# First stage of a fused two-layer kernel: SP issue order, psum banks of the shared FFN, and places of weight splits, statistics and transposes moved

## The chip, the cores and the metric

One core of one Trainium2 chip runs the whole program. The time is device microseconds of one execution. Before the change three runs took 1861.59, 1862.48 and 1869.21 us, median 1862.48. The profiled execution is the one of 1861.59 us; its span, from the first to the last instruction, is 1859.9 us. Engines: PE multiplies matrices, DVE is the vector engine, ACT the scalar engine, POOL a third elementwise engine that also issues DMAs, SP issues DMAs only.

## The reference, cut to what matters

Four residual steps over `x` of 4 x 512 x 512. The first two are computed in the stage that the change touches:

```
x = x + xattn0(ctx_512, layernorm(x))     # x is blended with a top-k sparse matrix A made from ctx
x = x + ffn0(layernorm(x))                # top-2 of 8 experts, plus a shared expert of width 704:
                                          #   hs = silu(xf @ sw1.T) * (xf @ sw3.T);  y += hs @ sw2.T
x = x + xattn1(layernorm(x), ctx_512)     # low-rank attention, 16 heads
x = x + ffn1(layernorm(x))
```

Step one, for one batch: `sim` = Q K^T of 512 x 512, the 153 largest of each row are kept, `A = sigmoid(sim) * kept`, and x becomes a blend of layernorm(x) and (A + A^T)/2. The third step's weights are folded once, head by head, from its given factors.

## The kernel before, in words

`stage_first` is a loop over four blocks b = 0..3, one batch of 512 tokens each, written out engine by engine; nothing reorders it. Each engine runs its own list of instructions in order, and semaphores (`s_...`) tie the lists together. In block b three jobs are interleaved:

- **The top-k of block b**, on DVE: four rounds `probed` and one `recounted` (L749, L779) count how many of `sim` lie over a guessed threshold, then `eights`, `picked`, `masked` and the blend into x.
- **Four heads h = 4b..4b+3 of the folding.** PE does `folded(h)` (L1036; its last matmul is L1046, which writes psT) and `folded_query(h)` (L1048). ACT does `prepared(h)` (L533), which splits off the high halves into `st_q`, `st_v`, `st_k`; DVE does `folded_low(h)` (L695), which writes the low halves. SP loads the factors: `load_folded` (L374) may only issue when PE's `folded` of the head before is done (`s_vps`), `load_kr` (L385) when `folded_low` of the head before is done (`s_plo`). After two heads `store_pair` (L389) writes the staging tiles to memory with three DMAs; `prepared` of the next even head waits until they have landed (`s_wst`, L539). `folded(h+1)` on PE waits for `folded_low(h)`.
- **The shared FFN of the block before**, f = b-1, in six pieces p. PE does `gate(f,p)` and `up(f,p)`, 12 matmuls each, and later `down(f,t)` for four token tiles. ACT does `silu(f,p)` on the gate, DVE `hidden(f,p)` (silu times up), ACT and DVE split the product. The width 704 is 5 x 128 + 64; piece 1 (`MIX`) carries the last 64 gate rows and the last 64 up rows in one matmul group. Before the change it went to the psum tile psU[1]; all other gates go to the single tile psG, and ups to psU[p % 2].

On DVE the order around piece 1 is: `probed(b,0)`, `probed(b,1)`, `hidden(f,0)`, `folded_low(4b)`, `probed(b,2)`, `hidden(f,1)` (L670). On PE it is `gate(f,0)`, `folded(4b)`, `up(f,0)`, `folded_query(4b)`, `gate(f,1)`, `gate(f,2)`, `folded(4b+1)`, `up(f,2)`, and so on.

At the end of a block DVE takes the statistics of the new x, ACT takes a root, DVE inverts it and makes `shift2` (L915), ACT `normed` (L564) writes normalized rows, PE transposes them, ACT `high` and DVE `low` (L838) write the 16-bit halves `xT`, and `scores` and `gate(f,0)` of the next block need all four of them. The statistics of the next block (`x_stats` L711, `sim_stats`, `factors`) are interleaved there.

The shared weights arrive in six raw pieces, each split by ACT (`piece`, L498) and DVE (`low_piece`, L690); pieces 4 and 5 are the down weights.

After block 3 DVE makes the places of the tokens in the experts (L934 to L1010), which need `scores` of block 3 and two small matmuls (L1206) that stand behind `gate(3,1)` on PE. POOL then scatters the rows with 32 indirect DMAs (L489), and the next stage begins when they have landed.

Of the kernel before, what the change touches and what calls it, by code (L numbers as in the profile page):

```python
# [11 lines left out]
P = 128  # L12
B, S, D = 4, 512, 512
KD = D // P
# [231 lines left out]
def stage_first(nc, keep, d, scratch, e_raw, s_eraw):  # L246
# [10 lines left out]
    def place_of(j):  # L257
        return j + (j >= MIX)

    with ExitStack() as ctx:  # L260
# [112 lines left out]
        def _(sp):  # L373
# [47 lines left out]
            for h in range(H):  # L421
                b, hh = h // NT, h % NT
                if hh == 0 and b >= 1 and b + 1 < B:
                    load_ctx(b + 1)
                if h % 2 == 0 and h >= 2:
                    store_pair(h // 2 - 1)
                if h + 1 < H:
                    load_folded(h + 1)
                if h + 1 < H:
                    load_query(h + 1)  # L430
                if hh == 1 and 1 <= b and b + 1 < B:
                    load_x(b + 1, s_x)
# [61 lines left out]
        def _(a):  # L494
# [50 lines left out]
            def silu(f, p):  # L545
                if f < 0:
                    return
                a.wait_ge(s_g, 6 * f + p + 1)
                low_of(a, f, p - 3)
                q = slice(0, sw.REST) if p == MIX else slice(0, P)  # L550
                nc.scalar.activation(sg[p % 3][q, :], (psU[p % 2] if p == MIX else psG)[q, :], ACT.Silu, scale=1.0 / SC).then_inc(s_silu, 1)
# [43 lines left out]
            for b in range(B):  # L595
# [11 lines left out]
                if b == 1:  # L607
                    piece(4)
                hidden(f, 0)
                if b == 1:  # L610
                    piece(5)
# [19 lines left out]
                wc_out(h + 2)  # L631
                silu(f, 4)
# [6 lines left out]
                hidden(f, 5)  # L639
                a.wait_ge(s_var, b + 1)  # L640
                nc.scalar.activation(std2[:, :], mv2[:, :, 1], ACT.Sqrt, bias=keep.eps[:, 0:1]).then_inc(s_std, 1)
                normed(b)
                for n in range(NT):
                    high(b, n)
                    if more and n == 1:
                        deviations(b + 1)
# [15 lines left out]
        def _(v):  # L662
            def hidden(f, p):

                if f < 0:
                    return
                v.wait_ge(s_silu, 6 * f + p + 1)
                if p == MIX:
                    r = sw.REST
                    nc.vector.scalar_tensor_tensor(sg[p % 3][0:r, :], psU[p % 2][r:P, :], 1.0 / SC, sg[p % 3][0:r, :],  # L670
                                                   ALU.mult, ALU.mult).then_inc(s_h32, 1)
                else:
                    n = 5 * f + full(p)
                    v.wait_ge(s_u, n + 1)
                    nc.vector.scalar_tensor_tensor(sg[p % 3][:, :], psU[p % 2][:, :], 1.0 / SC, sg[p % 3][:, :],
                                                   ALU.mult, ALU.mult).then_inc(s_h32, 1)
# [176 lines left out]
            for b in range(B):  # L853
# [9 lines left out]
                if b == 1:  # L863
                    low_piece(4)
                probed(b, 2)
                if b == 1:
                    low_piece(5)
# [13 lines left out]
                hidden_low(f, 2)  # L881
                eights(b, (2, 3))
# [27 lines left out]
                last.then_inc(s_var, 1)  # L910
                take(f, 1)
# [5 lines left out]
                if b + 1 < B:  # L917
                    v.wait_ge(s_x, 16 * (b + 1))
                    x_stats(b + 1)
                low(b, 0)  # L920
                low(b, 1)
                if b + 1 < B:
                    sim_stats(b + 1)
                take(f, 2)
                low(b, 2)
                low(b, 3)
# [3 lines left out]
                take(f, 3)  # L930
# [90 lines left out]
        def _(pe):  # L1021
# [76 lines left out]
            def gate(f, p):  # L1098
                if f < 0:
                    return  # L1100
                if f == 0 and p == 0:
                    pe.wait_ge(s_slo, 4)
                    pe.wait_ge(s_mix, 1)
                pe.wait_ge(s_lo, 4 * f + 4)
                if p == MIX:
                    upto(pe, s_h32, 6 * f + p - 1)
                else:
                    upto(pe, s_silu, 6 * f + p - (p == MIX + 1))
                w = sw.mixed[:, :, :, :] if p == MIX else sw.up[0][:, :, :, full(p) * P:(full(p) + 1) * P]
                split_matmuls(nc, (psU[p % 2] if p == MIX else psG)[:, :],  # L1110
                              [(lambda hl, k=k: w[:, hl, k, :], lambda hl, k=k: xT[f % 2][:, k, hl, :])
                               for k in range(KD)]).then_inc(s_g, 1)

            def up(f, p):
# [3 lines left out]
                upto(pe, s_h32, 6 * f + p - 1)  # L1118
                w = sw.up[1][:, :, :, j * P:(j + 1) * P]
                split_matmuls(nc, psU[p % 2][:, :], [(lambda hl, k=k: w[:, hl, k, :], lambda hl, k=k: xT[f % 2][:, k, hl, :])  # L1120
                                                     for k in range(KD)]).then_inc(s_u, 1)

            def down(f, t):
# [7 lines left out]
                if f == 0 and t == 0:  # L1131
                    pe.wait_ge(s_slo, 6)
# [20 lines left out]
            for b in range(B):  # L1153
# [1129 lines left out]
```

## Time and profile before

| | |
|---|---|
| median of 3 runs | 1862.48 us |
| profiled execution | 1861.59 us, span 1859.9 us |
| PE busy | 1680.8 us, 90% |
| DVE busy | 1080.5 us, 58% |
| ACT busy | 696.9 us, 37% |
| mean granted TensorE clock | 0.953 |
| end of POOL's scatter (end of the first stage's work) | about 360 us |

The slices of the page show two regions in which PE is not full: the first 100 us and the change from the first to the second stage. The first stage is about 365 us of the 1860. In it PE and DVE are both busy for most of the time, so what counts there is which of the two waits for the other, and where. A timeline row gives start, duration, engine, line, operation, output and inputs, and in brackets how long its engine was idle before it and who ended that.

### The profile page before, as it was taken

The page shows a single profiled execution, that of the slowest core. Times are in us where ns is not written, and L with a number is a line of the kernel's source. Part 1 is how long each engine was busy: PE and PEld are TensorE (multiplying, and loading weights), DVE is VectorE, ACT ScalarE, POOL GpSimd, SP SyncE. Part 2 cuts the span into 40 slices and gives each one's busy share as a digit, 9 for nine tenths or more (in the row PEclk, how much of TensorE's full clock was granted, in tenths as well). Part 3 has the DMA queues.
Part 4 walks back from the last instruction along what each step waited for, and adds up shares of the span by engine and source line. Part 5 has one row for each costly group of instructions (what it writes and reads, how often), then busy time and mean ns, then how long its engine had stood idle before and what let it go on. Part 6 is the DMA issues. An engine that isn't in the chain of part 4 may idle for free. (4 is left out here: it accounts for less than half of the span.)

```text
span 1859.9 us, 28904 instructions
## 1 busy us (share of the span) xinstructions
PE 1680.8 (90%) x10260; PEld 835.4 (45%) x10261; DVE 1080.5 (58%) x2353; ACT 696.9 (37%) x1412; POOL 459.0 (25%) x523
## 2 busy tenths in 40 slices
PE   5598898499999547999999999999799999999999
PEld 2344444256566323444444444444344444444444
DVE  6888886122222248878888887777574333334332
ACT  5334333023222236666666666666331111111000
POOL 3000001577777514234223322222000000000000
PEclk8599999789999869999999999999899999999999
DMA  6353550555545450001000000000211000000001
GB/s 197 100 172 109 173 178 32 191 177 168 176 164 179 155 181 24 1 13 35 1 1 24 24 1 1 1 1 1 93 44 46 23 23 23 24 0 1 1 34 57
DMA packets 68426, 132.61 MB, mean 71 GB/s; under 512 B 15184, under 2 KB 25808, under 8 KB 66768
## 3 DMA queue, kind: packets, MB, share of 16 engines
q1 hardware_dynamic: 52976, 80.12, 13.0%
q0 software_dynamic: 11616, 43.52, 7.1%
q10 hardware_dynamic: 3712, 7.34, 1.1%
q8 instruction: 76, 1.25, 0.3%
q14 instruction: 46, 0.38, 0.1%
HBM read 88.75 MB, written 42.21 MB: 70 GB/s over the span
## 5 line engine op out<-in xcount | busy, mean ns | idle before, releaser
L1895 POOL TENSOR_SCALAR p<-p,rinv 128x512 f32<-128x512 f32 x256 | 184.4, 732 | 433.0 <-DVE rinv L2108 433.0
L2038 ACT ACTIVATE p<-psS,nmx 128x512 f32<-128x512 f32 x256 | 173.8, 683 | 137.5 <-DVE nmx L2112 137.4
L2117 DVE TENSOR_TENSOR pT<-psT,pT 128x512 f16<-128x512 f32 x256 | 174.9, 684 | 49.8 <-ACT pT L2031 49.8
L1598 ACT ACTIVATE f_silu<-f_psG 128x512 f32<-128x512 f32 x64 | 38.2, 597 | 396.9 <-PE f_psU L155 396.9
L1647 DVE SCALAR_TENSOR_TENSOR f_silu<-f_psU,f_silu 128x512 f32<-128x512 f32 x64 | 44.3, 692 | 217.3 <-ACT f_silu L1598 217.3
L2031 ACT ACTIVATE pT<-psT 128x512 f16<-128x512 f32 x256 | 138.9, 594 | 82.5 <-PE psT L1938 79.9
L2112 DVE TENSOR_REDUCE nmx<-psS 128x1 f32<-128x512 f32 x256 | 163.8, 681 | 3.9 <-PE psS L1924 1.9
L1911 PE MATMUL psQK<-xT_later,wqc 128*128 128x512 f16 x384 | 97.0, 390 | 14.7 <-DVE K L2093 14.7
L1938 PE MATMUL psT<-ident,p 64*128 64x64 f32 x2048 | 91.9, 230 | 17.1 <-DVE pT L2117 17.0
L1924 PE MATMUL psS<-K,Q 64*128 64x512 f16 x768 | 105.8, 381 | 1.0 <-ACT p L2038 1.0
L1938 PEld LDWEIGHTS psT<-ident,p 64*128 64x128 f32 x2048 | 75.2, 139 | 69.2 <-issue 60.8
L153 PE MATMUL f_psG<-xT_later,f_w 128*128 128x512 f16 x256 | 97.7, 382 | 8.9 <-DVE xT_later L133 8.9
L1961 PE MATMUL psO<-wvo,cx 128*128 128x512 f16 x256 | 97.1, 379 | 1.9 <-DVE cx L2099 1.9
L153 PE MATMUL psC<-pT,kvs 128*128 128x512 f16 x256 | 97.7, 382 | 0.0
L154 PE MATMUL f_psG<-xT_later,f_w 128*128 128x512 f16 x256 | 97.7, 382 | 0.0
L155 PE MATMUL f_psG<-xT_later,f_w 128*128 128x512 f16 x256 | 97.5, 381 | 0.0
L154 PE MATMUL psC<-pT,kvs 128*128 128x512 f16 x256 | 97.0, 379 | 0.0
L155 PE MATMUL psC<-pT,kvs 128*128 128x512 f16 x256 | 97.0, 379 | 0.0
L1962 PE MATMUL psO<-wvo,cx 128*128 128x512 f16 x256 | 97.0, 379 | 0.0
L1963 PE MATMUL psO<-wvo,cx 128*128 128x512 f16 x256 | 97.0, 379 | 0.0
L153 PE MATMUL f_psU<-xT_later,f_w 128*128 128x512 f16 x256 | 97.0, 379 | 0.0
L154 PE MATMUL f_psU<-xT_later,f_w 128*128 128x512 f16 x256 | 97.0, 379 | 0.0
(313 smaller groups left out, 3570.2 us busy)
## 6 DMA issues: line engine op xcount, KB each, us to landing
e_raw<-in_w_e POOLq DMA_DIRECT2D x19, 768.0 KB, 4.7
f_raw<-in_w SPq DMA_DIRECT2D x12, 1024.0 KB, 4.8
expert_inputs<-zeros SPq DMA_DIRECT2D x8, 1280.0 KB, 5.9
e_x<-expert_inputs SPq DMA_DIRECT2D x39, 256.0 KB, 2.9
expert_outputs<-e_y SPq DMA_DIRECT2D x39, 256.0 KB, 2.1
x<-in_x SPq DMA_DIRECT2D x4, 1024.0 KB, 6.2
r_wo<-in_woT SPq DMA_DIRECT2D x16, 256.0 KB, 3.2
r_wq<-in_wq SPq DMA_DIRECT2D x16, 256.0 KB, 2.9
```

Source lines behind the costliest of these rows:

```text
L153: nc.tensor.matmul(out, lhs(0), rhs(0), start=i == 0, stop=False)
L154: nc.tensor.matmul(out, lhs(0), rhs(1), start=False, stop=False)
L155: last = nc.tensor.matmul(out, lhs(1), rhs(0), start=False, stop=i == n - 1)
L1895: nc.gpsimd.tensor_scalar(p32[n % 2][h][:, :], p32[n % 2][h][:, :], rinv[:, n % 2, h:h + 1], 1.0, ALU.mult, ALU.mult).then_inc(s_norm, 1)
L1911: last = nc.tensor.matmul(psQK[:, :], *all_mm[i], start=i == 0, stop=i == len(all_mm) - 1)
L1924: last = nc.tensor.matmul(psS[h][:, :], Q[p % 2][rows, i, t * P:(t + 1) * P], K[p % 2][rows, j, :], start=(i, j) == (0, 0), stop=(i, j) == ...
L1938: last = nc.tensor.transpose(psT[part][:, (h * NT + l) * R:(h * NT + l + 1) * R], p32[n % 2][h][rows, l * P:(l + 1) * P], keep.ident[rows, ...
L1961: nc.tensor.matmul(psO[t % 2][:, :], cs(0), ws(0), start=k == 0, stop=False)
L2031: nc.scalar.activation(half_of(n, part, 0), turned_half(part), ACT.Copy).then_inc(s_thi, 1)
L2038: nc.scalar.activation(p32[i][h][:, :], psS[h][:, :], ACT.Exp, bias=nmx[:, i, h:h + 1], accum_out=rsum[:, i, h:h + 1]).then_inc(s_exp, 1)
L2112: nc.vector.tensor_reduce(nmx[:, n % 2, h:h + 1], psS[h][:, :], AX.X, ALU.max, negate=True).then_inc(s_max, 1)
L2117: nc.vector.tensor_tensor(half_of(n, part, 1), turned_half(part), half_of(n, part, 0), ALU.subtract).then_inc(s_tlo, 1)
```

## The change

Nothing is computed differently. What moves:

- SP: in the loop over heads `load_folded(h+1)` stands ahead of `store_pair`.
- Piece 1 of the shared FFN goes to psG, not to psU[1]. `gate(f,2)` then waits for `hidden(f,1)` on DVE, which reads psG's upper half; `gate(f,1)` waits for `silu(f,0)`. The five ups alternate over the two psU tiles among themselves, and wait for the `hidden` two ups before.
- Pieces 4 and 5 of the shared weights are split in block 0 instead of block 1, and PE's wait for them moves from `down(0,0)` to `gate(0,0)`.
- DVE: `x_stats(b+1)` stands ahead of the wait for the root; `sim_stats`, `factors` and `first_guess` of the next block ahead of the four `low`. ACT: `deviations` ahead of the four `high`.
- PE: `down(f,2)` stands ahead of the first two transposes, `down(f,3)` ahead of the last two.

```
 SP, loop over heads
+                if h + 1 < H:
+                    load_folded(h + 1)
                 if h % 2 == 0 and h >= 2:
                     store_pair(h // 2 - 1)
-                if h + 1 < H:
-                    load_folded(h + 1)
                 if h + 1 < H:
                     load_query(h + 1)
...
 ACT, silu
-                nc.scalar.activation(sg[p % 3][q, :], (psU[p % 2] if p == MIX else psG)[q, :], ACT.Silu, scale=1.0 / SC).then_inc(s_silu, 1)
+                nc.scalar.activation(sg[p % 3][q, :], psG[q, :], ACT.Silu, scale=1.0 / SC).then_inc(s_silu, 1)
...
 ACT, loop over blocks
-                if b == 1:
-                    piece(4)
                 hidden(f, 0)
-                if b == 1:
-                    piece(5)
...
                 wc_out(h + 2)
+                if b == 0:
+                    piece(4)
                 silu(f, 4)
...
                 hidden(f, 5)
+                if b == 0:
+                    piece(5)
                 a.wait_ge(s_var, b + 1)
...
                 normed(b)
+                if more:
+                    deviations(b + 1)
                 for n in range(NT):
                     high(b, n)
-                    if more and n == 1:
-                        deviations(b + 1)
...
 DVE, loop over blocks
                 folded_low(h)
-                if b == 1:
-                    low_piece(4)
                 probed(b, 2)
-                if b == 1:
-                    low_piece(5)
                 hidden(f, 1)
...
                 hidden_low(f, 2)
+                if b == 0:
+                    low_piece(4)
                 eights(b, (2, 3))
...
                 last.then_inc(s_var, 1)
+                if b == 0:
+                    low_piece(5)
+                if b + 1 < B:
+                    v.wait_ge(s_x, 16 * (b + 1))
+                    x_stats(b + 1)
                 take(f, 1)
                 v.wait_ge(s_std, b + 1)
...
                 if b + 1 < B:
-                    v.wait_ge(s_x, 16 * (b + 1))
-                    x_stats(b + 1)
-                low(b, 0)
-                low(b, 1)
-                if b + 1 < B:
                     sim_stats(b + 1)
                 take(f, 2)
-                low(b, 2)
-                low(b, 3)
                 if b + 1 < B:
                     factors(b + 1)
                     first_guess(b + 1)
-                take(f, 3)
+                for n in range(NT):
+                    low(b, n)
+                    if n == 1:
+                        take(f, 3)
...
 PE, gate
                 if f == 0 and p == 0:
-                    pe.wait_ge(s_slo, 4)
+                    pe.wait_ge(s_slo, 6)
...
-                if p == MIX:
-                    upto(pe, s_h32, 6 * f + p - 1)
-                else:
-                    upto(pe, s_silu, 6 * f + p - (p == MIX + 1))
+                upto(pe, s_silu, 6 * f + p)
+                if p == MIX + 1:
+                    pe.wait_ge(s_h32, 6 * f + p)
...
 PE, up
-                upto(pe, s_h32, 6 * f + p - 1)
+                n = 5 * f + j
+                if n >= 2:
+                    pe.wait_ge(s_h32, 6 * ((n - 2) // 5) + place_of((n - 2) % 5) + 1)
...
 PE, loop over blocks
                 down(f, 1)
+                down(f, 2)
                 normed(b, 0)
                 normed(b, 1)
-                down(f, 2)
+                down(f, 3)
                 normed(b, 2)
                 normed(b, 3)
-                down(f, 3)
```

On SP, at the first step that stores a pair (the same piece comes at each of the seven such steps), L376 to L379 are `load_folded` and L391 to L394 `store_pair`:

```order
 L383 DMA r_wq<-in_wq 128x512 [waits prep_wq_in_psum]
 L387 DMA r_kr<-in_wkr 128x64 [waits prep_lo]
-L391 DMA wqc_scratch<-st_q 128x1024 [waits prep_lo]
-L392 DMA wvo_scratch<-st_v 128x2x1024
-L394 DMA wkr_scratch<-st_k 128x256
 L376 DMA r_kcq<-in_kcqT 128x3x128 [waits prep_vo_in_psum]
 L377 DMA r_qr<-in_wqr 128x3x64
 L378 DMA r_kckv<-in_kckv 128x128
 L379 DMA r_wo<-in_woT 128x512
+L391 DMA wqc_scratch<-st_q 128x1024 [waits prep_lo]
+L392 DMA wvo_scratch<-st_v 128x2x1024
+L394 DMA wkr_scratch<-st_k 128x256
```

The three stores now stand behind a load that waits for PE's `folded` of the current head (`prep_vo_in_psum`).

On PE in block 1, between the mixed piece `gate(0,1)` (tile s_mixed) and `gate(0,2)` (tile s_w), the kernel before has:

```order
L153 MATMUL f_psU<-xT_0,s_mixed 128x512
L154 MATMUL f_psU<-xT_0,s_mixed 128x512
L155 MATMUL f_psU<-xT_0,s_mixed 128x512
L153 MATMUL f_psG<-xT_0,s_w 128x512 [waits shared_silu,ln1_lo]
L154 MATMUL f_psG<-xT_0,s_w 128x512
```

and the changed kernel:

```order
L153 MATMUL f_psG<-xT_0,s_mixed 128x512
L154 MATMUL f_psG<-xT_0,s_mixed 128x512
L155 MATMUL f_psG<-xT_0,s_mixed 128x512
L153 MATMUL f_psG<-xT_0,s_w 128x512 [waits shared_h32,shared_silu,ln1_lo]
L154 MATMUL f_psG<-xT_0,s_w 128x512
```

The order stays; `gate(0,2)` has a new wait, `shared_h32`, the semaphore of `hidden`.

On DVE at the end of block 0, from the statistics of the new x (BN_AGGR mv) on, the kernel before has:

```order
L909 BN_AGGR mv<-st 128x2 x4
L913 RECIPROCAL rstd<-std 128x4
L915 SCALAR_TENSOR_TENSOR shift<-mv,rstd 128x4
L713 BN_STATS st<-x 128x6 x4
L840 TENSOR_TENSOR xT_0<-f_psT,xT_0 128x4x128 x2
L718 BN_STATS st<-sim 128x6 x4
```

and the changed kernel:

```order
L907 BN_AGGR mv<-st 128x2 x4
L693 SCALAR_TENSOR_TENSOR s_w<-A_then_rows,s_w 128x1536
L713 BN_STATS st<-x 128x6 x4
L916 RECIPROCAL rstd<-std 128x4
L918 SCALAR_TENSOR_TENSOR shift<-mv,rstd 128x4
L718 BN_STATS st<-sim 128x6 x4
```

A weight split (L693, block 0 only) and the four statistics of the next x now stand between the statistics and `shift2`, and the `low` (L840) come later.

## Rows read from the trace of the kernel before

**Rows 1.** Busy time in block 2; columns: each engine, PEclk, DMA share, GB/s

```profile
161.64:232.43 70.79, 65.50 (x365) 34.79 (x362) 59.45 (x186) 29.75 (x55) 0.00 (x0) 0.98 0.51 166
```

**Rows 2.** PE in block 2, timeline; start, duration, engine, line, operation, [idle before]

```profile
165.24 1.08 PE L1046 MATMUL f_psT<-r_wo,r_kckv 128*128 128x512 f32 x2
...
173.95 0.38 PE L153 MATMUL f_psG<-xT,s_w 128*128 128x512 f16 x1
...
190.78 1.08 PE L1046 MATMUL f_psT<-r_wo,r_kckv 128*128 128x512 f32 x2
...
198.53 0.85 PE L1044 MATMUL f_psA<-r_qr,r_kcq 128*128 128x64 f32 x6 [0.44 <-issue]
```

**Rows 3.** SP's waits before 300 us, and landing times of the third store

```profile
SPq L376 <- PE f_psT L1046: 106.4, 13, 28.1
...
DMA to landing us min/median/max: 2.8/3.4/5.8
```

**Rows 4.** SP in block 2, timeline: last DMA of `load_folded(9)`

```profile
167.84 0.43 SPq L379 DMA_DIRECT2D r_wo<-in_woT  x1
```

**Rows 5.** ACT in block 2, timeline: first and last instruction of `prepared(8)`

```profile
169.83 0.38 ACT L540 ACTIVATE st_q<-f_psA 128x256 f16<-128x256 f32 x1 [2.58 <-issue]
...
170.59 0.26 ACT L543 ACTIVATE st_k<-r_kr 128x64 f16<-128x64 f32 x1
```

**Rows 6.** DVE in block 2, timeline: first and last instruction of `folded_low(8)`, then `hidden(1,1)`

```profile
172.21 0.41 DVE L698 SCALAR_TENSOR_TENSOR st_q<-f_psA,st_q 128x256 f16<-128x256 f32 x1
...
173.14 0.22 DVE L701 SCALAR_TENSOR_TENSOR st_k<-r_kr,st_k 128x64 f16<-128x64 f32 x1
...
178.21 0.69 DVE L670 SCALAR_TENSOR_TENSOR s_silu<-f_psU,s_silu 64x512 f32<-64x512 f32 x1
```

**Rows 7.** PE in block 1, timeline, the same four places as in block 2

```profile
92.75 1.08 PE L1046 MATMUL f_psT<-r_wo,r_kckv 128*128 128x512 f32 x2
...
101.45 0.38 PE L153 MATMUL f_psG<-xT,s_w 128*128 128x512 f16 x1
...
119.06 1.08 PE L1046 MATMUL f_psT<-r_wo,r_kckv 128*128 128x512 f32 x2
...
129.43 0.85 PE L1044 MATMUL f_psA<-r_qr,r_kcq 128*128 128x64 f32 x6 [1.61 <-issue]
```

**Rows 8.** PE in block 3, timeline, the same places

```profile
236.03 1.08 PE L1046 MATMUL f_psT<-r_wo,r_kckv 128*128 128x512 f32 x2
...
242.96 0.38 PE L153 MATMUL f_psG<-xT,s_w 128*128 128x512 f16 x1
...
257.53 0.85 PE L1044 MATMUL f_psA<-r_qr,r_kcq 128*128 128x64 f32 x6 [1.68 <-issue]
258.22 1.25 PE L1046 MATMUL f_psT<-r_wo,r_kckv 128*128 128x512 f32 x2
...
269.37 0.85 PE L1044 MATMUL f_psA<-r_qr,r_kcq 128*128 128x64 f32 x6
```

**Rows 9.** DVE, timeline: a down-weight split of block 1; `x_stats(1)` in block 0

```profile
107.67 1.76 DVE L693 SCALAR_TENSOR_TENSOR s_w<-A_then_rows,s_w 128x1536 f16<-128x1536 f32 x1
...
76.97 2.46 DVE L713 BATCH_NORM_STATS2 st<-x 128x6 f32<-128x512 f32 x4
```

**Rows 10.** PE, timeline: `scores(0)`; first transposes at the end of block 3

```profile
86.13 0.19 PE L153 MATMUL f_psA<-gate_w_split,xT 128*128 128x8 f16 x1 [2.83 <-DVE xT L840]
...
291.36 1.36 PE L1082 MATMUL f_psT<-ident,A_then_rows 128*128 128x128 f32 x8 [2.75 <-ACT A_then_rows L567]
```

**Rows 11.** PE in two gates of block 3; columns: busy, PEclk, DMA share, GB/s

```profile
260.79:266.02 5.23, 5.23 (x16) 0.52 0.54 141
270.98:273.73 2.75, 2.75 (x15) 1.00 0.02 6
```

**Rows 12.** POOL's scatter, groups by line: busy, mean ns, idle before

```profile
L489 POOL DMA_INDIRECT expert_inputs<-A_then_rows,place_in_experts x32 | 31.5, 984 | 27.1 <-DVE place_in_experts L1010 17.6 <-issue 9.4
```

**Rows 13.** Waits, 0 to 420 us: PE at the start of the next stage

```profile
PE e_psX L1452 <- DMA e_x<-expert_inputs: 20.8, 1, 20.8
```

More of the change, by code:

```diff
@@ L669, in hidden @@
                     r = sw.REST
-                    nc.vector.scalar_tensor_tensor(sg[p % 3][0:r, :], psU[p % 2][r:P, :], 1.0 / SC, sg[p % 3][0:r, :],
+                    nc.vector.scalar_tensor_tensor(sg[p % 3][0:r, :], psG[r:P, :], 1.0 / SC, sg[p % 3][0:r, :],
                                                    ALU.mult, ALU.mult).then_inc(s_h32, 1)
@@ L674, in hidden @@
                     v.wait_ge(s_u, n + 1)
-                    nc.vector.scalar_tensor_tensor(sg[p % 3][:, :], psU[p % 2][:, :], 1.0 / SC, sg[p % 3][:, :],
+                    nc.vector.scalar_tensor_tensor(sg[p % 3][:, :], psU[n % 2][:, :], 1.0 / SC, sg[p % 3][:, :],
                                                    ALU.mult, ALU.mult).then_inc(s_h32, 1)
@@ L1101, in gate @@
                 if f == 0 and p == 0:
-                    pe.wait_ge(s_slo, 4)
+                    pe.wait_ge(s_slo, 6)
                     pe.wait_ge(s_mix, 1)
                 pe.wait_ge(s_lo, 4 * f + 4)
-                if p == MIX:
-                    upto(pe, s_h32, 6 * f + p - 1)
-                else:
-                    upto(pe, s_silu, 6 * f + p - (p == MIX + 1))
+                upto(pe, s_silu, 6 * f + p)
+                if p == MIX + 1:
+                    pe.wait_ge(s_h32, 6 * f + p)
                 w = sw.mixed[:, :, :, :] if p == MIX else sw.up[0][:, :, :, full(p) * P:(full(p) + 1) * P]
-                split_matmuls(nc, (psU[p % 2] if p == MIX else psG)[:, :],
-                              [(lambda hl, k=k: w[:, hl, k, :], lambda hl, k=k: xT[f % 2][:, k, hl, :])
-                               for k in range(KD)]).then_inc(s_g, 1)
+                split_matmuls(nc, psG[:, :], [(lambda hl, k=k: w[:, hl, k, :], lambda hl, k=k: xT[f % 2][:, k, hl, :])
+                                              for k in range(KD)]).then_inc(s_g, 1)
             def up(f, p):
@@ L1117, in up @@
                 j = full(p)
-                upto(pe, s_h32, 6 * f + p - 1)
+                n = 5 * f + j
+                if n >= 2:
+                    pe.wait_ge(s_h32, 6 * ((n - 2) // 5) + place_of((n - 2) % 5) + 1)
                 w = sw.up[1][:, :, :, j * P:(j + 1) * P]
-                split_matmuls(nc, psU[p % 2][:, :], [(lambda hl, k=k: w[:, hl, k, :], lambda hl, k=k: xT[f % 2][:, k, hl, :])
+                split_matmuls(nc, psU[n % 2][:, :], [(lambda hl, k=k: w[:, hl, k, :], lambda hl, k=k: xT[f % 2][:, k, hl, :])
                                                      for k in range(KD)]).then_inc(s_u, 1)
@@ L1130, in down @@
                     pe.wait_ge(s_badread, f + 2)
-                if f == 0 and t == 0:
-                    pe.wait_ge(s_slo, 6)
                 cols = slice(t * P, (t + 1) * P)
```

## The prediction, made blind

> **What bounds the kernel now.** I read first the page's busy shares and 40 slices (PE 90% of the span), then the busy time of single blocks, the timeline of PE and DVE through each block, and last SP's own waits. The change lies wholly in the first stage. In block 2 PE is busy for 65.5 of 70.8 us and DVE for 59.5 [rows 1]: either engine can become the limit there, and the reader should see that neither has 10 us to give away. In block 2 PE goes from the end of `folded(8)` at 166.32 (165.24 + 1.08) straight to `gate(1,2)` at 173.95, and reaches `folded(11)` at 198.53 with 0.44 us idle before it [rows 2]. The stage ends with POOL's scatter: 32 DMAs of 31.5 us with 9.4 us between them, begun when DVE's places are ready [rows 12]. These 40.9 us are fixed, so what the path to the places loses is lost from the whole time; PE's rest of the FFN lies beside the scatter, with 20.8 us to spare before the next stage feeds it [rows 13].
>
> **The change part by part.**
>
> *Splits 4 and 5 in block 0.* A split takes DVE 1.76 us [rows 9], about 1.7 with the overlap into the next instruction. In block 0 DVE is the chain, and PE waits 2.83 us for it before `scores(0)` at 86.13 [rows 10]. So split 4 costs 1.7 on the path. Split 5 stands between the statistics and `shift2`: 1.7 more. ACT's two halves lie in its idle time.
>
> *x_stats ahead of shift2.* The 2.46 us [rows 9] used to run beside ACT's `normed`. Now it delays `shift2` by 2.4, so 5.8 in block 0 together with the two splits. Something comes back: the wait for the root is covered, and `deviations` no longer stands between two `high`. I put that at 0.8 and take +5.0; bounds 3.5 (only the splits count) and 5.8. In blocks 1 and 2 the same delay falls beside `down(f,2)`, which now fills the gap in which PE waited for `normed` (2.75 us in block 3 [rows 10], the same in blocks 1 and 2); two transposes then wait for the later `low`. Walked through with the same durations, `scores` comes about 0.2 us later in each: +0.4. Block 3 has no x_stats, so the filled gap gains up to 2.75 there; but `gate(3,1)` now waits for `silu(3,0)`, which ACT does after the router's exponentials, and the two matmuls for the places stand behind it. I take 0, bounds -2.75 and +2.75.
>
> *load_folded ahead of store_pair.* SP's load waits for `folded` on PE, 106.4 us in 13 waits [rows 3]; it never waited for the stores, so moving it up gains nothing. The stores now start only after it: the last load issue ends at 168.27, 1.95 after `folded(8)` ended at 166.32 [rows 2, 4]; the third store starts about 0.95 later (two issues of some 0.45 each) and lands 3.4 after that [rows 3]. That is 6.3 us after `folded`. `prepared(8)` waits for this landing; before, it started at 169.83 [rows 5], 3.5 after `folded`. Behind it on ACT stand `projected`, `hidden` and `silu(f,1)`; on DVE `folded_low`, the third count and `hidden(f,1)` wait.
>
> *Piece 1 in psG.* `gate(f,2)` now waits for `hidden(f,1)`, on DVE behind `folded_low` and `probed(b,2)`: from 172.21 to 178.90, 6.7 us [rows 6]. Behind `gate(f,2)` on PE stands everything else of the block. The looser wait of the ups gives nothing back, because `up(f,2)` stands behind that gate in PE's list.
>
> So in each block, from the end of `folded(4b)` to `gate(f,2)`: 6.3 for the store, 1.0 for `prepared` (169.83 to 170.85 [rows 5]), 6.7 on DVE, 0.1 for handing over: 14.1 us. Then PE's work up to the end of `folded(4b+2)` as before. Then the second pair of the block: 6.3 + 1.0, `folded_low` 1.15 (172.21 to 173.36 [rows 6]) and 0.1, 8.5 us until `folded(4b+3)` may start. `picked`, `masked` and the rest of the block follow from there.
> - Block 1 [rows 7]: before 93.83 to 101.45 is 7.6 and 120.14 to 129.43 is 9.3. Change 14.1 - 7.6 + 8.5 - 9.3 = +5.7. (The two splits that leave this block stood on DVE between `folded_low(4)` and `hidden(0,1)`. The 6.7 is block 2's, without them, so their going is counted.)
> - Block 2 [rows 2]: 7.6 and 191.86 to 198.53, 6.7. Change 6.5 + 1.8 = +8.3.
> - Block 3 [rows 8]: 237.11 to 242.96 is 5.9 and 259.47 to 269.37 is 9.9; between them 1.68 us of idle PE goes. Change 8.2 - 1.4 - 1.7 = +5.1.
>
> Together +19.1. Bounds: with the fastest landing, 2.8, six times 0.6 less; with the slowest, 5.8 [rows 3], six times 2.4 more: 15.5 to 33.5.
>
> *The clock.* Each of the three new gaps of PE before `gate(f,2)` is 14.1 less 7.6 or 5.9, so 6.5 to 8.2 us. After two shorter gaps in block 3 the granted clock fell to half: that gate took 5.23 us at 0.52, a later one 2.75 at 1.00 [rows 11], 2.5 us lost. A gap of 2.75 before the transposes did not bring it down (1.36 us for the eight [rows 10]). Bounds: 0 and three times 2.5. I take two falls, +5.0.
>
> The Trainium skill, "TensorE: Matmul & The Clock Gate", section "What's actually happening", says that the half rate is PE's default and that activity releases it; an idle stretch brings it back. By that rule every one of the three gaps is followed by half rate, +7.5; by the row that kept its clock one could say 0.
>
> *The cover behind the places.* `gate(3,2)` now waits for `hidden(3,1)`, which stands on DVE behind the places. So about 35 us of PE work (eight gates and ups of 2.6, four downs of 3.7, estimated from the 2.75 of a gate [rows 11] less its overlap, and as 17 such matmuls) start with the scatter instead of before it. The scatter of 40.9 us plus its landing hides them, with some 5 us left; if that margin went, what is over it would show in full. I count 0.
>
> Sum: 5.0 + 0.4 + 0 + 19.1 + 5.0 = +29.5 us. On the profiled execution's 1861.6 us that gives 1891. Its span is 1.7 us shorter than its time, and the median of the runs 0.9 us longer; neither matters here.
>
> **The rivals.**
>
> *The stores land in time.* If they do not hold `prepared` (it then starts 3.5 us after `folded`), only the new wait of `gate(f,2)` is left. In block 1 the first stretch is 2.8 shorter. In blocks 2 and 3 DVE itself reaches `hidden(f,1)` no earlier than before (178.90 in block 2 [rows 6]; 12.6 us after `folded`, 1.5 less than 14.1), so some 1.5 and 1.9 less. The second pairs are about 2.5 shorter each. That is 13.7 less: +16, 1877. For it: SP has idle time. Against: the landing is a duration of the trace, and the order on SP is strict.
>
> *The stores land late.* They follow four loads at once. With 5.8 per landing and a clock that falls each time: +46, 1908.
>
> *The new wait is free.* If DVE has done `hidden(f,1)` before `gate(f,1)` ends, the blocks lose nothing, block 1 is rid of two splits (3.5), and three gaps of 2.75 are filled: 5.0 - 3.5 - 8.3 = -7, 1855, not slower. It decides at the end of `gate(f,1)`. Against: in block 2 `hidden(1,1)` ended at 178.90, `gate(1,2)` had begun at 173.95 [rows 2, 6], 5 us too early; DVE would have to be that much faster.
>
> **How the numbers follow.** Forecast (both waits cost): 0.70, own range 1881 to 1901. Stores in time: 0.16. Stores late: 0.07. New wait free: 0.04, near no change. Something unseen: 0.03. The range 1874 to 1903 holds the forecast and most of the first rival. A measurement of this kernel tells 0.5%, 9 us, from no change. Slower by more: 0.91; within it: 0.06 (the free wait, half of the unseen); faster: 0.03.
>
> **What would show it.** In the changed kernel's trace: PE idle 6 to 8 us before the first matmul of `gate(f,2)` in blocks 1 to 3, released by DVE's `hidden` of the 64-row piece; SP's stores directly behind `load_folded`; ACT's `prepared` of heads 4, 8 and 12 starting about 6 us after `folded` with PE's matmuls long done; `scores(0)` near 91 us instead of 86; half clock after the gaps; POOL's scatter starting about 30 us later than before, and everything behind it shifted by the same. I am wrong if `gate(f,2)` starts without a gap, if `prepared` follows `folded_query` at once, or if the scatter starts within 10 us of its old place.

## The result, and the profile after

The changed kernel takes 1912.77 us (median of 4 runs, 1908.67 to 1918.25), the kernel before 1865.85 in the runs beside it: a ratio of 1.0251, 95% interval 1.0224 to 1.0277. The direction was forecast, the size was not: 1891 with a range up to 1903 was predicted. Of the 22 us between 1891 and 1912.77 four are the base, as the forecast was added to 1861.6 and not to 1865.85. The profiled execution took 1905.57 us, 44.0 more than that of before.

Where the loss is can be read from two places. `scores(b)` started 5.3 us later than before in block 0, then 17.6, 32.3 and 42.8 later in blocks 1 to 3, and the next stage started 44.9 later. Behind that the rest of the program took 1491.4 us here and 1492.4 before. So the whole loss lies in the first stage, and five sixths of it (37.5 us from `scores(0)` to `scores(3)`) in the blocks that the prediction spoke of.

Busy time of block 2, cut as in [rows 1], 0.81 us behind the start of `scores`; columns as there:

```profile
179.26:264.73 85.47, 68.88 (x365) 35.11 (x362) 59.71 (x185) 28.85 (x55) 0.00 (x0) 0.92 0.43 137
```

Against [rows 1] the block is 14.7 us longer with the same count of matmuls and the same DVE time. PE is busy 3.4 us more (the same work at a granted clock of 0.92 instead of 0.98) and idle 11.3 us more.

PE in block 2, timeline, the answer to [rows 2]: `folded(8)`, `gate(1,2)`, `folded(10)`, `folded(11)`, and the start of `gate(1,5)`:

```profile
184.56 1.08 PE L1045 MATMUL f_psT<-r_wo,r_kckv 128*128 128x512 f32 x2
...
201.24 0.59 PE L153 MATMUL f_psG<-xT,s_w 128*128 128x512 f16 x1 [7.82 <-DVE s_silu L670]
...
219.43 1.08 PE L1045 MATMUL f_psT<-r_wo,r_kckv 128*128 128x512 f32 x2
...
230.39 0.85 PE L1043 MATMUL f_psA<-r_qr,r_kcq 128*128 128x64 f32 x6 [3.64 <-issue]
...
232.64 0.63 PE L153 MATMUL f_psG<-xT,s_w 128*128 128x512 f16 x1
```

The bracket of `gate(1,2)` names the new wait: 7.82 us idle, released by DVE's `hidden(1,1)` (L670). From the end of `folded(8)` (185.64) to the gate it is 15.6 us, where the prediction had 14.1. The first matmul of that gate takes 0.59 us instead of 0.38; the clock granted over the gate was 0.66 (below).

SP behind `folded(8)`, timeline, the answer to [rows 4]: four loads, three stores, the next load:

```profile
185.67 0.38 SPq L376 DMA_DIRECT2D r_kcq<-in_kcqT  x1
...
187.15 0.43 SPq L379 DMA_DIRECT2D r_wo<-in_woT  x1
187.62 0.43 SPq L391 DMA_DIRECT2D wqc_scratch<-st_q  x1
188.10 1.30 SPq L392 DMA_DIRECT2D wvo_scratch<-st_v  x1
189.45 0.50 SPq L394 DMA_DIRECT2D wkr_scratch<-st_k  x1
189.99 0.43 SPq L383 DMA_DIRECT2D r_wq<-in_wq  x1
```

ACT and DVE behind it, timelines, the answers to [rows 5] and [rows 6]: first instruction of `prepared(8)`; first and last of `folded_low(8)`; `hidden(1,1)`:

```profile
193.36 0.38 ACT L540 ACTIVATE st_q<-f_psA 128x256 f16<-128x256 f32 x1 [7.65 <-DMA wkr_scratch<-st_k]
```

```profile
194.40 0.43 DVE L698 SCALAR_TENSOR_TENSOR st_q<-f_psA,st_q 128x256 f16<-128x256 f32 x1 [5.38 <-ACT st_k L543]
...
195.34 0.21 DVE L701 SCALAR_TENSOR_TENSOR st_k<-r_kr,st_k 128x64 f16<-128x64 f32 x1
200.40 0.69 DVE L670 SCALAR_TENSOR_TENSOR s_silu<-f_psG,s_silu 64x512 f32<-64x512 f32 x1
```

This is the predicted chain, link by link: loads, stores, landing (ACT waits 7.65 us for it), `prepared`, `folded_low`, the third count (195.5 to 200.4), `hidden(1,1)`, `gate(1,2)`. Its first link is longer than forecast: from the end of `folded(8)` to `prepared(8)` 7.72 us, not 6.3. The same stretch takes 7.38, 7.93, 7.57, 7.45 and 7.38 at the other five stores on the path. The prediction reckoned with 1.95 for the loads, some 0.95 for two issues and 3.4 for the landing. In five of the six places one store's issue took 1.30 to 1.55 us instead of 0.43 (here L392), with 3.4 to 4.0 from the start of the third issue to `prepared` (here 3.9); in the sixth, behind `folded(14)` at 302 us, the issues took 0.43 to 0.57 and that last stretch 4.4.

Waits from 0 to 355 us (PE), to 400 us (ACT), and ahead of the next stage (PE, the answer to [rows 13]):

```profile
PE f_psG L153 <- DVE s_silu L670: 24.6, 3, 9.3
```

```profile
ACT st_q L540 <- DMA wkr_scratch<-st_k: 43.0, 7, 8.9
```

```profile
PE e_psX L1449 <- DMA e_x<-expert_inputs: 11.2, 1, 11.2
```

Three waits of a gate for the bank, seven of `prepared` for a store; neither row was there before. The cover behind the places held: PE still idles 11.2 us of the former 20.8 before the next stage.

The granted clock in gates that follow a gap, the answer to [rows 11]; columns: busy, PEclk, DMA share, GB/s:

```profile
104.71:107.46 2.75, 2.75 (x13) 1.00 0.79 261
...
115.00:119.58 4.58, 4.58 (x15) 0.60 0.00 0
147.05:150.97 3.92, 3.92 (x15) 0.70 0.50 141
201.20:205.31 4.11, 4.07 (x14) 0.66 0.00 0
232.64:236.44 3.80, 3.80 (x16) 0.72 0.57 140
265.14:269.58 4.44, 4.44 (x20) 0.62 0.00 0
286.40:290.57 4.17, 4.12 (x14) 0.65 0.00 0
313.89:318.02 4.13, 4.13 (x15) 0.67 0.01 4
```

The first row is `gate(0,1)`, nothing idle ahead of it: 2.75 us at full clock. The others ran largely at 1.2 GHz: `gate(f,2)` three times after 7.5 to 9.3 us of idling, `gate(f,5)` three times after the 3.4 to 4.0 us in which PE waits ahead of `folded(4b+3)`, and `gate(2,0)` (`gate(1,0)`, at 179.67, took 4.44 as well) after two idle stretches of only 1.5 us. That is eight falls, 11.6 us by these durations. Two were forecast. (A ninth, `gate(3,2)` with 4.81 us after 8.62 us of idling, lies beside the scatter. The fall of before, `gate(2,4)` [rows 11], is gone: 2.76 us. It lay in a stretch that the forecast replaces as a whole.)

### The profile page after: what moved, and what is told of

It is laid out like the page before. It is cut to its first block and busy times, and to the rows that moved or that the text cites. A ratio compares the mean times of both kernels' runs of the same rounds, so it can differ in the third digit from the quotient of the medians.

```text
span 1903.8 us, 28904 instructions
## 1 busy us (share of the span) xinstructions
PE 1689.7 (89%) x10260; PEld 836.9 (44%) x10261; DVE 1080.3 (57%) x2353; ACT 695.7 (37%) x1412; POOL 458.9 (24%) x523
```

## The experiments

Theory M is the prediction's mechanism with the sizes just read. "Stage" means the start of the next stage in the one profiled execution, against 367.54 us before; the rest of the program behind it took 1490 to 1502 us in these executions with nothing changed there, so single totals scatter by some us and the stage tells more about the mechanism. Block 0's own start moves as well: DVE's first selection (L790) lies at 50.1 to 53.0 us. Where a few us matter, the stage is counted from that selection (315.0 us before, 360.1 in the changed kernel).

**Taking the edits apart.** e1 puts SP's order back, e2 the banks, e3 both; e4 keeps SP's order and gives the stores a second set of staging tiles.

```
e1   -  if h + 1 < H: load_folded(h + 1)       (moved behind store_pair again)
e2   -  psG for every gate, psU[n % 2]         (piece 1 in psU[p % 2] again)
     +  upto(pe, s_silu, 6 * f + p - (p == MIX + 1))
e3   e1 and e2
e4   -  upto(a, s_wst, 48 * (h // 2))
     +  upto(a, s_wst, 48 * (h // 2 - 1))      (st_q, st_v, st_k: two of each)
```

> The changed kernel with SP's order put back: stores ahead of the loads; shared FFN's banks, splits, statistics and down order stay changed. Theory M (the two edits are links of one chain: late store, prepared(4b), folded_low(4b), hidden(f,1), gate(f,2)): the landing term of 7.6 us is gone from all six places, the wait of gate(f,2) for the bank stays at about 7 us less, so a few us a block are left, with about half of the clock falls: 12 to 20 us above the kernel before, 1878 to 1886 us. Rival G (the bank alone does it): 35 to 47 us above, 1901 to 1913 us, with gate(f,2) still 15 us after folded(4b). Rival S (the store alone): 5 to 8 us above (what the splits in block 0 cost), 1871 to 1874 us, and no clock fall at gate(f,2).

> The changed kernel with the banks of the shared FFN put back (piece 1 in a psU bank, gate(f,2) bound by the silu before it alone); SP's order stays changed. Theory M: the late store still holds prepared(4b), folded_low(4b) and with it folded(4b+1), but gate(f,2) now runs in that wait and at its own place, so some 5 us a block come back (its 4.3 us and hidden(f,1) of about 1 us): 25 to 35 us above the kernel before, 1891 to 1901 us. Rival G: 5 to 8 us above, 1871 to 1874 us. Rival S: 40 to 47 us above, 1906 to 1913 us, nothing gained.

> The changed kernel with both SP's order and the banks put back: left are the splits in block 0, the places of statistics and deviations, and the order of transposes and down products. Theory M: scores(0) 5 us later as in the changed kernel, block 1 about 3 to 4 us shorter without its two splits, tails as in the changed kernel: 2 to 8 us above the kernel before, 1868 to 1874 us, with gate(f,2) at 2.75 us. Rival T (the tail's new order and the falls of the clock behind it are the larger part): 20 us or more above, 1886 us or more.

> The changed kernel, SP's order and all, with two sets of staging tiles used in turn, so that prepared(4b) and prepared(4b+2) wait for the store of two pairs before and not of the last one. Theory M (the price of SP's order is the wait for the store's landing, not the place of the loads): prepared starts as soon as its psum is there, as with SP's order put back: 10 to 20 us above the kernel before, 1876 to 1886 us, and no row of ACT waiting for a store. Rival L (the loads in front, or their traffic, hold something else: the raw tiles, the query's load): the wait moves to another row, 35 us or more above, 1901 us or more.

| run | median us | ratio to before | 95% interval | stage |
|---|---|---|---|---|
| e1, bank alone changed | 1883.82 | 1.0080 | 1.0063 to 1.0098 | +13.7 |
| e2, SP alone changed | 1887.24 | 1.0103 | 1.0086 to 1.0120 | +23.0 |
| e3, neither | 1866.96 | 0.9997 | 0.9984 to 1.0010 | +3.6 |
| e4, both, no wait for the last store | 1884.26 | 1.0082 | 1.0059 to 1.0105 | +19.9 |
| the changed kernel | 1912.77 | 1.0251 | 1.0224 to 1.0277 | +44.9 |

(All five carry the splits in block 0 and the new tail.) By the ratios, and counted from e3, the bank alone costs 15 us, SP's order alone 20, and both 47: 12 us more than the sum. At the next stage it is 10, 19 and 41, again 12 more than the sum. The profiles show where. Times from the end of one `folded` to the end of another on PE, blocks 1, 2, 3:

| | `folded(4b)` to `folded(4b+1)` | `folded(4b+2)` to `folded(4b+3)` |
|---|---|---|
| e3, neither | 11.91, 11.91, 10.14 | 7.92, 7.93, 11.09 |
| e1, bank alone | 17.15, 17.59, 17.59 | 7.93, 7.93, 8.76 |
| e2, SP alone | 11.91, 11.90, 11.65 | 14.74, 14.50, 11.91 |
| both | 21.38, 21.24, 21.04 | 12.56, 12.33, 11.81 |

PE in block 2 of e1, then of e2, timelines:

```profile
171.98 1.08 PE L1045 MATMUL f_psT<-r_wo,r_kckv 128*128 128x512 f32 x2
...
184.82 0.59 PE L153 MATMUL f_psG<-xT,s_w 128*128 128x512 f16 x1 [3.97 <-DVE s_silu L670]
189.57 1.08 PE L1045 MATMUL f_psT<-r_wo,r_kckv 128*128 128x512 f32 x2
```

```profile
177.09 1.08 PE L1045 MATMUL f_psT<-r_wo,r_kckv 128*128 128x512 f32 x2
...
188.99 1.08 PE L1045 MATMUL f_psT<-r_wo,r_kckv 128*128 128x512 f32 x2
...
214.88 1.51 PE L1043 MATMUL f_psA<-r_qr,r_kcq 128*128 128x64 f32 x6 [3.64 <-issue]
```

In e2 the first pair's late store costs PE nothing in blocks 1 and 2 and 1.5 us in block 3: 11.90 us from one `folded` to the next here, as with the store in time, because PE runs gates and products that don't wait for it. Theory M said that it would hold `folded(4b+1)`; that was wrong in two blocks of three, and e2 came out 4 us under its lower bound. Only with the bank changed too does PE stand behind this store, and then the landing adds 3.5 to 4.2 us to the 5.2 to 7.5 of the bank. The second pair's store costs 6.6 to 6.8 us by itself in blocks 1 and 2, and 4.4 to 4.6 on top of the bank. What both cost above the sum of each is 9.8 us in the first column and 2.1 less in the second. Another 3.4 us come from `gate(1,0)` and `gate(2,0)`, which took 2.75 us in e1 and 4.44 in the other three; the rest of the surplus lies in other stretches, and was not taken apart.

e1 fell into the interval of theory M, both rivals for it fall.

e4 has the median of e1 and its two stretches (17.08, 17.14, 17.66 and 7.93, 7.93, 8.50 us), with the waits for the last store gone from ACT's list and SP's order as changed: in these stretches the price of that order is the wait for the landing, and the place of the loads costs nothing by itself. Rival L, which forecast 1901 us or more, falls. That the loads cost nothing anywhere is not shown: the next stage starts 6.2 us later in e4's profile than in e1's, 3.2 of it in `gate(1,0)` and `gate(2,0)` (4.28 and 4.42 us in e4, 2.75 in e1), most of the rest between the last `folded` and the end of blocks 1 and 2.

e3, expected at 2 to 8 us above, measured no change in its total and +3.6 at the next stage (see below); rival T, with 20 us or more, falls.

**The wait on DVE.** e9 swaps two calls in the changed kernel:

```
-  probed(b, 2)
   hidden(f, 1)
+  probed(b, 2)
```

> The changed kernel with two calls on VectorE swapped: hidden(f,1), which frees the bank for gate(f,2), ahead of the third count, which takes 4.87 us. Theory M (gate(f,2) waits for hidden(f,1), and that only for its place in VectorE's list behind the count): gate(f,2) starts 4.3 to 4.8 us earlier in each of three blocks, 12 to 15 us less in all, perhaps 2 to 4 more where its own fall of the clock goes: 1895 to 1901 us where the changed kernel stood at 1913. Rival D (VectorE's counts are the path of the block, picked and masked wait for them, and what gate(f,2) wins is waited for there): the bank's wait shrinks as much and the time falls by less than 5 us, 1908 us or more.

1899.03 us, ratio 1.0183 (1.0158 to 1.0207), stage +30.5 instead of +44.9. DVE and PE in block 2, timelines:

```profile
190.46 0.21 DVE L701 SCALAR_TENSOR_TENSOR st_k<-r_kr,st_k 128x64 f16<-128x64 f32 x1
191.47 0.69 DVE L670 SCALAR_TENSOR_TENSOR s_silu<-f_psG,s_silu 64x512 f32<-64x512 f32 x1 [0.80 <-ACT s_silu L551]
```

```profile
192.31 0.58 PE L153 MATMUL f_psG<-xT,s_w 128*128 128x512 f16 x1 [3.83 <-DVE s_silu L670]
```

The bank's wait went from 7.82 to 3.83 us here, and from 24.6 to 12.2 in the three blocks; the gate started 4.0 to 4.5 us earlier, counted from `scores`. The stage gained 14.4 us, or 12.2 counted from DVE's first selection (347.9 against 360.1), the medians 14. So the count ahead of `hidden(f,1)` was on the path for nearly its whole length, and no later wait on DVE took the gain back. Rival D falls.

**The clock.** Extra products keep PE at work while it waits; their results are overwritten.

```
   def fill(f, n, done, count):
       pe.wait_ge(s_h32, done)
       for i in range(count):
           nc.tensor.matmul(psU[n % 2], sw.up[1][:, 0, 0, 0:P], xT[f % 2][:, 0, 0, :], ...)
e5      gate(f, 1)
   +    fill(f, 5 * f + 1, 6 * f, 28)
        gate(f, 2)
e6 +    12 ahead of folded(h + 3), 5 ahead of normed(b, 0), 5 ahead of scores(f)
e7      e3 with the 5 and the 5 alone
e11     e7 with 12 more ahead of bad_sum(b)
```

> The changed kernel with 28 extra 128x512 f16 products between gate(f,1) and gate(f,2) of every block, into the psU bank that up(f,2) overwrites next; they read tiles that are there, nothing uses them, and they are to fill some 6 of the 7.5 to 9.3 us that TensorE waits for the bank. Theory C (the idle wait drops the granted clock, and gate(f,2) at half clock is on the path): gate(f,2) goes from 4.1 to 4.6 us to 2.75 us in three blocks, 4.6 us less in all, 1905 to 1909 us where the changed kernel stood at 1913. Rival N (the fall costs nothing, since what follows gate(f,2) waits for another engine anyway): gate(f,2) at 2.75 us and a time within 1.5 us of 1913. Rival X (the extra products run into the end of the wait, or hold PE's queue): 1916 us or more.

> As the last one, and extra products of the same kind ahead of the other falls too: 12 before folded(4b+3) (ahead of gate(f,5)), 5 before the first transposes of the normed rows and 5 before scores (ahead of gate(f,0) of the next block). Theory C: gate(f,2), gate(f,5) and gate(f,0) all at 2.75 us, the whole 10 us that the falls add against the kernel before come back: 1901 to 1905 us. Rival N: all at 2.75 us in the records and a time within 2 us of 1913.

> SP's order and the banks of the kernel before, the other changes kept (splits in block 0, statistics, deviations, transposes and down order), and 5 extra products before the first transposes of the normed rows and 5 before scores of every block. Without them gate(f,0) of this variant runs at half clock in blocks 2, 3 and the last (4.44, 4.44, 4.18 us). Theory C: it goes to 2.75 us, 1.7 us in two or three places: 3.4 to 5 us under that variant, 1861 to 1865 us where the kernel before stands at 1868. Rival N (folded(4b) behind gate(f,0) waits for nothing that this moves, ACT and DVE set the pace there): within 1.5 us of 1867.

> The variant of e7 (SP's order and banks of before, the other edits kept, extra products before the first transposes and before scores) with 12 more extra products before bad_sum of every block, where TensorE idles ahead of gate(3,4), which takes 4.37 us in e7. Theory C: gate(3,4) at 2.75 us, 1 to 2 us less than e7: 1860 to 1862 us against 1868 of the kernel before. Rival N: nothing (the idle time there is VectorE's and PE catches up), 1862 us; or 1 to 4 us more where the products delay bad_sum and gate(f,4) in blocks that had no idle time.

| run | median us | ratio | 95% interval | stage |
|---|---|---|---|---|
| e5 | 1907.33 | 1.0204 | 1.0179 to 1.0229 | +43.3 |
| e6 | 1904.82 | 1.0188 | 1.0164 to 1.0212 | +34.5 |
| e7 | 1862.10 | 0.9962 | 0.9947 to 0.9977 | -1.5 |
| e11 | 1870.90 | 1.0026 | 1.0011 to 1.0041 | +6.9 |

e6, gates that took 3.8 to 4.6 us in the changed kernel (`gate(f,0)` twice, `gate(f,5)` twice, `gate(f,2)` twice); windows as above:

```profile
175.20:177.95 2.75, 2.75 (x22) 1.00 0.03 6
256.40:259.15 2.75, 2.75 (x22) 1.00 0.00 0
223.80:226.55 2.75, 2.75 (x16) 1.00 0.28 77
303.70:306.45 2.75, 2.75 (x15) 1.00 0.00 0
114.90:117.65 2.75, 2.72 (x14) 1.00 0.00 0
194.70:197.45 2.75, 2.75 (x15) 1.00 0.00 0
```

With the gaps filled seven of the eight gates run at full clock (`gate(2,2)` took 4.07 us, with 2.92 us still idle ahead of it; `gate(3,0)`, 2.75 in the changed kernel, took 4.44), and the stage gives back 10.4 us, the ratios some 12. So the falls are an effect of the idling and lie on the path; rival N falls. e5 is less clean: `gate(f,2)` fell to 2.75 us in blocks 1 and 2 but stayed at 4.42 in block 3 with 2.6 us still idle ahead of it, `gate(f,5)` was slower by 0.04 to 0.7 us than in the changed kernel, and the profiled stage started 1.6 us earlier. That is no gain: counted from DVE's first selection (50.54 us in e5, 52.33 in the changed kernel) it came 0.2 us later. The medians moved by 5 and the ratios by 9 with intervals that overlap. So e5 does not show that filling this wait alone pays, though its median lies where theory C put it.

e7 against e3, windows of `gate(1,0)` and `gate(2,0)` in e3, then in e7:

```profile
162.97:167.41 4.44, 4.44 (x20) 0.62 0.00 2
234.71:239.15 4.44, 4.44 (x20) 0.62 0.00 0
```

```profile
162.90:165.66 2.76, 2.76 (x21) 1.00 0.00 0
231.90:234.70 2.80, 2.80 (x22) 1.00 0.02 6
```

e7 is faster than e3, and by 0.23 to 0.53% than the kernel before; in the profiles its next stage starts 5.1 us ahead of e3's and 1.5 ahead of that of before. So the half-rate gates that the new tail brings had cost about what it gains; one of them, `gate(3,0)`, still takes 4.44 us in e7. PE ahead of the first transposes and of `scores(1)`, in e3 and in e7:

```profile
154.27 1.36 PE L1081 MATMUL f_psT<-ident,A_then_rows 128*128 128x128 f32 x8 [1.46 <-ACT A_then_rows L567]
161.75 0.18 PE L153 MATMUL f_psA<-gate_w_split,xT 128*128 128x8 f16 x1 [1.58 <-DVE xT L840]
```

```profile
154.20 1.36 PE L1081 MATMUL f_psT<-ident,A_then_rows 128*128 128x128 f32 x8 [0.38 <-ACT A_then_rows L567]
...
161.68 0.18 PE L153 MATMUL f_psA<-gate_w_split,xT 128*128 128x8 f16 x1 [0.50 <-DVE xT L840]
```

`scores(1)` starts at the same time to 0.1 us; only the idling is shorter, 0.4 and 0.5 us instead of 1.5 and 1.6. Before the change PE waited 2.75 us ahead of these transposes, with down products directly behind, and none ahead of `scores(1)`; there `gate(1,0)` took 2.75 us.

The length of such short stretches does not settle it, though. In e1 the same two, of 1.45 and 1.57 us and of 1.46 and 1.58, were followed by `gate(1,0)` and `gate(2,0)` at 2.75 us; and one of 1.57 us ahead of `scores(3)`, with none ahead of the transposes, was followed by 4.44 us in e7 and by 2.75 in the changed kernel. What else decides was not tried.

e11 shows the limit. The gate that fell in block 3 of e7 (`gate(2,4)` as counted here, `gate(3,4)` in the forecast) is back at 2.76 us, but the run is 9 us slower than e7 and above what either theory forecast. PE in block 2 of e11, where e7 had no idle time at this place:

```profile
195.49 1.08 PE L1045 MATMUL f_psT<-r_wo,r_kckv 128*128 128x512 f32 x2
196.41 2.75 PE L1118 MATMUL f_psU<-xT,s_w 128*128 128x512 f16 x12
199.09 0.19 PE L1060 MATMUL f_psD<-ones,bad 128*1 128x1 f32 x2
```

The 2.75 us of extra work stand on the path: blocks 1 to 3 grew by 4.0, 2.6 and 1.7 us over e7.

**Block 0 and the tail.** e8 is the kernel before with the splits of pieces 4 and 5 in block 0, e10 the kernel before with x_stats ahead of `shift2`, the earlier statistics and deviations and the down order; e12 has the down order alone and the products of e11.

```
e8   -  if b == 1: piece(4) ... low_piece(5)
     +  if b == 0: piece(4) ... low_piece(5)
e10     last.then_inc(s_var, 1)
     +  x_stats(b + 1)
        ...
     +  down(f, 2)
        normed(b, 0)
        normed(b, 1)
     -  down(f, 2)           (and down(f, 3) ahead of the last two)
e12     the four lines of down(f, 2) and down(f, 3), and fill
```

> The kernel before with one edit alone: the splits of weight pieces 4 and 5 in block 0 and not in block 1. Forecast of the prediction's working: scores(0) some 3.5 us later (two low halves of 1.73 us on VectorE), nothing given back: 1870 to 1874 us. Rival B (block 1 gives back what block 0 pays, the two halves on VectorE and the two on ScalarE were on its path too): scores(0) 3 to 4 us later, scores(1) within 1 us of before, 1866 to 1869 us.

> The kernel before with the edits of the block's tail alone: x_stats ahead of shift2, statistics and deviations earlier, the third and fourth down product ahead of transposes. Forecast of the prediction's working: scores(0) 2 to 4 us later and that for good, 1870 to 1874 us. Theory P (scores(0) comes 4 us later, but the first guess and the counts of block 1 on VectorE start no later, and they pace the block): scores(0) 3.5 to 4.5 us later, scores(1) within 1.5 us of before, 1867 to 1871 us, with gate(f,0) of blocks 2 and 3 at about 4.4 us instead of 2.75.

> The kernel before with one edit of the change alone, the third and fourth down product ahead of the transposes on TensorE, and the extra products of e11 in all three places. Left as before: SP, the banks, the splits, and VectorE's and ScalarE's order. If the change's tail order is a gain once the clock is held up: 1858 to 1863 us. Rival: the down products ahead of the transposes gain nothing without x_stats being moved too, since VectorE's low then makes the second transposes wait: 1866 us or more.

| run | median us | ratio | 95% interval | stage |
|---|---|---|---|---|
| e8 | 1868.01 | 0.9998 | 0.9984 to 1.0012 | +1.7 |
| e10 | 1865.25 | 0.9996 | 0.9982 to 1.0010 | -0.7 |
| e12 | 1867.39 | 1.0005 | 0.9990 to 1.0021 | +0.7 |

Because block 0's start moves, `scores(0)` has to be counted from DVE's first selection (L790). First row before, then e8, e10, e3:

```profile
52.50 0.94 DVE L790 SCALAR_TENSOR_TENSOR rest<-hit,sim 128x512 f32<-128x512 uint8 x1
```

```profile
50.44 0.95 DVE L790 SCALAR_TENSOR_TENSOR rest<-hit,sim 128x512 f32<-128x512 uint8 x1
```

```profile
52.30 0.95 DVE L790 SCALAR_TENSOR_TENSOR rest<-hit,sim 128x512 f32<-128x512 uint8 x1
```

```profile
52.42 0.95 DVE L790 SCALAR_TENSOR_TENSOR rest<-hit,sim 128x512 f32<-128x512 uint8 x1
```

From there to `scores(0)` it is 33.6 us before [rows 10], 36.5 in e8 (86.93), 34.9 in e10 (87.20), 38.4 in e3 (90.84). So the splits cost 2.9 us at `scores(0)`, the tail's order 1.3, and the two together 4.8: the working of the prediction (5.0, of it 3.4 for the splits) was right at that place. But the totals show no loss: e8, e10 and e3 all lie within 0.2% of before, and their intervals end at +0.12% (2.2 us) or lower. Block 1, from `scores(0)` to `scores(1)`, takes 74.7 us before and 70.9 in e3: it is rid of its two splits. DVE does not begin to count earlier there: in e3 its first guess (L744) stands at 86.25 us against 86.75 before, but its first count (L738) at 90.70 against 87.17. Of the 3.8 us that block 1 gains, 3.1 lie from the end of `folded(6)` to that of `folded(7)` (7.92 us instead of 11.05). By the totals the forecast for e8 and e10 falls that the delay stays, and that of 2 to 8 us above for e3 too. The profiles do not settle it: counted from the selection the next stage starts 3.7 us later than before in e8 and in e3, and 0.5 earlier in e10. So the splits may leave a loss of some 2 to 4 us that the totals do not show. Of e12 it can't be told whether the down order gains by itself: e11 showed since that its extra products ahead of `bad_sum` cost.

## Why the prediction was wrong, point by point

- *Splits and x_stats, +5.0.* Right in size at `scores(0)`: +5.3 in the changed kernel, +4.8 counted from the selection in e3. That it is a lasting loss is open: where nothing else is late, e3's total shows none (ratio 0.9997, up to 1.0010), its profile 3.7 us at the next stage.
- *load_folded ahead of store_pair: the term of 6.3 us a landing.* Right in its mechanism (e4: with the landing's wait gone, the stage gets back 25.0 us, the median 28), wrong in size: 7.6 us on average over six, +7.6 us in all. What was missed is that the stores right behind four loads were slower here than the stores of before, in an issue of 1.30 to 1.55 us or in the 4.4 us behind it. The bound in the text (2.4 more a landing) did hold it, but the sum took the median of the landings of before, where those four loads did not stand directly ahead.
- *Piece 1 in psG, 14.1 us from `folded(4b)` to `gate(f,2)`.* Measured 15.3 to 15.6, the difference being the landing. The 6.7 us on DVE were right: e9 removes the count from them and 12 to 14 us go.
- *Rival "the stores land in time", 1877.* This is e1, +15 by its ratio and +13.7 at the next stage where the rival was priced at +16.
- *The blocks, +19.1.* With the clock mostly kept up, blocks 1 to 3 of e6 take 241.1 us from `scores(0)` to `scores(3)`, against 214.6 before: +26.4. The forecast for them is 19.1 + 0.4, and with the landing's 7.6 it is 27.1.
- *The clock, two falls, +5.0.* This step failed, in count above all. Eight gates fell, each by 1.1 to 1.8 us where 2.5 was reckoned, and e6 shows what they cost: from `scores(0)` to `scores(3)` it takes 241.1 us and the changed kernel 252.2, so 11.1 us instead of 5.0. The text took two of three falls at `gate(f,2)`; it was three. It did not see that the wait ahead of `folded(4b+3)`, which the sum had, drops the clock as well, nor that the new tail leaves two short idle stretches in place of a longer one, though the fall of before [rows 11] had followed two of 1.68 [rows 8] and 1.20 us. The Trainium skill, "TensorE: Matmul & The Clock Gate", section "What's actually happening", has the half rate as the default and activity as what lifts it; the trace agrees with it at all three gates (0.60, 0.66, 0.65), where I had weighed it against a row that kept its clock and split the difference. The same page's section "A second HAM failure mode: psum-queue depth-cycling" tells of micro-idles between groups of matmuls that make the clock oscillate; by that, short idle stretches in a row can bring the half rate. `gate(1,0)` and `gate(2,0)` after 1.5 and 1.6 us agree with it in the changed kernel (4.44 us, and 2.75 in e7, where the stretches are 0.4 and 0.5 us); in e1 the same stretches as in the changed kernel brought no fall (2.75 us).
- *The end, 0.* It took 2.1 us: from `scores(3)` to the next stage 68.9 us against 66.8 before. DVE's `total` waited 2.2 us for the two matmuls of the places, which stand behind `gate(3,1)`, and in e2, with the bank put back, the stretch takes 66.8; that is the cost which the text had named and set against a gain of 2.75.
- Together 7.6 for the landing, 6 for the clock (11.1 less 5.0) and 2.1 at the end make 15.7 us beyond the forecast 29.5, and 45.2 stands against 44.9 measured at the next stage.
- *The range* ended at 1903, though the text's own upper bounds (5.8, 0.4, 2.75, 33.5 and 7.5) add up to +50, 1911.5. The rival that had landing and clock at their ends stood at 1908 with 0.07; in the run both lay beyond their terms at once. That a longer landing itself makes more falls is likely, as a longer chain makes a longer gap, but no run varied the one alone.

## What to carry to other kernels

A wait's price depends on whether the engine behind it has other work: the first pair's late store cost nothing alone in two blocks of three and some 4 us a block once the bank put PE behind it, so price edits of one chain together and not one by one. Idle time on TensorE was paid twice in the changed kernel, as the gap and as a lower clock after it: behind each of the seven gaps of 3.4 to 9.3 us, and in two blocks behind two gaps of some 1.5 us. A few products that nobody reads bought most of that back in e6 and e7, but in e11, where the engine did not idle, they cost 2.6 and 4.0 us a block for 2.75 us of work. A store queued behind loads whose landing someone waits for should be counted from the load that releases it, with every issue between.

## What the runs showed of the hardware that was not expected

- One of three stores issued behind four loads on the same engine took 1.30 to 1.55 us to issue instead of 0.43, in five places of six (in e2 0.95 to 3.06, again in five of six). Its cause was not tried.
- Two idle stretches of 1.46 and 1.57 us that ended 7.5 us apart were followed by a gate at 0.62 of the clock in the changed kernel, and by one at 1.00 in e1; one of 2.75 us, before the change, was followed by full clock.
- Block 0's first selection began at 50.1 to 53.0 us, and the part behind the first stage, where nothing was changed, varied by 12 us from one profiled execution to another: for differences of a few us a stretch between two events of the stage tells more than the span.
